# Decoder layer: the feed-forward as float32r halves over pairs of sequences, cross biases in the copies, normalisations on VectorE

## Chip, cores, metric

The kernel runs on the 8 cores of one Trainium2 chip. Every core computes 4 of the 32 sequences (128 tokens of 256 features each) with its own copy of the weights; the cores exchange nothing. The metric is the device time in microseconds (us) of the slowest core.

## Reference

Each of three sublayers adds its result to x and normalises (mean and variance over the 256 features, no scale). Cut to what matters:

```python
x = _layernorm(x + _L0_attn_ref(x, w_qkv, w_proj))     # 16 heads of 16, q and k RMS-normed, softmax over 128 keys,
                                                       # the part of y along its own value removed, then w_proj
x = _layernorm(x + _L0_xattn_ref(x, ctx, ctx, Wq, bq, Wk, bk, Wv, bv))  # scores inside blocks of 8 tokens only
wg, wu, wd = (w.astype(f32) / 127 for w in (w_gate, w_up, w_down))      # integers of -127..127, 256 to 768 to 256
x = _layernorm(x + einsum('bsh,dh->bsd', silu(x @ wg.T) * (x @ wu.T), wd))
```

## The kernel before

A sequence is one tile t (0 to 3) of 128 tokens. The five engine programs (SyncE issues all DMAs; ScalarE, GpSimd, VectorE, TensorE) are written out by hand, call after call, at the end of each block, and semaphores tie them together; nothing reorders them. PSUM is one tensor `ps` of 8 banks, and tables at the top (QKV_BANK, X_BANK, GU_BANKS, DOWN_BANK) say which bank a stage uses.

Self-attention of a tile: `qkv`; on ScalarE `square`, on VectorE `sum_squares`, `roots` (12 short operations for the inverse root) and `normalise`; q and k are split in float16 halves (`stack_hi`, `q_lo` on GpSimd, `k_lo`); `turn_stacks` transposes them, `turned_q` and `turned_k` copy them out, `scores`, `exps`, `weighted_values`, `yt_out`, `turn_yt`, `remove_value`, `turn_y`, `y_feat`, `proj`, `residual1` with `statistics`, then on GpSimd `rstd1` and on ScalarE `norm1`.

Cross-attention: `key` and `value` take two tiles p at a time from the context; `query` one tile. All three add their bias by a further matmul of 2 rows (high and low part of the bias against ones). `key_out` and `value_out` copy on ScalarE; SyncE spreads the keys (8 DMAs) and takes the values through DRAM (2 stores, 16 loads) so that `cross_scores` and `cross_values` can work by 32-token groups. `cross_scores` begins with one matmul over the whole bank (4 rows of contraction, 128x512) that puts -1e30 outside the blocks, then 8 column-tiled matmuls. `cross_max`, `cross_exp`, `turn_weights`, `weights_out`, `cross_values`, `residual2`, `rstd2`, `norm2` follow.

Feed-forward, for a tile t and a third m of the hidden units: `turn_x2`, `x2_feat`; `gate_up(t, m)` makes 8 float32 products of 128 columns (helper `products`, L795) into one bank of GU_BANKS, `gate` applies Silu on ScalarE, `hidden` multiplies on VectorE, `down(t, m)` (L1031) adds 2 products of 256 columns to DOWN_BANK. `gate_up` number k waits for `hidden` k-2. A float32 product stands as two matmuls and two weight loads in the trace. `weights_float` turns the integer weights into float32 in place. `residual3`, `rstd3` (GpSimd: L507 variance plus eps, L508 minus mean, L511 power -1/2, L515 shift) and `norm3` (ScalarE, L409) end a tile, and SyncE stores it.

## Time and profile before

| | us |
|---|---|
| median of 3 runs | 109.55 (109.27 to 111.2) |
| the profiled execution | 110.11 |
| its span, slowest core (6) | 108.1 |
| spans of the 8 cores | 105.2 to 108.1 |
| mean granted TensorE clock of the cores | 0.980 to 0.999 |

The span runs from a core's first to its last instruction; 2.0 us of the execution lie around it. TensorE is busy for 91% of the span, VectorE for 55%, ScalarE for 51%, GpSimd for 29%. Busy time of matmuls is a union of overlapping records, so a stretch in which TensorE is always busy may still hold work at different rates; the start times of neighbouring rows tell the rate.

### The profile page before, as it was taken

How to read it: one execution, taken by the hardware profiler on the slowest of the kernel's cores; microseconds unless marked ns; L12 is line 12 of the kernel's file. 1: busy time of each engine (PE TensorE's matmuls, PEld its weight loads, DVE VectorE, ACT ScalarE, POOL GpSimd, SP SyncE). 2: the span in 40 equal slices, each digit the busy share in tenths (PEclk: the TensorE clock that was granted, in tenths of full speed). 3: DMA queues.
4: the chain of work that ended last, by engine and by line, in shares of the span. 5: the costliest groups of instructions: out<-in, count | busy, mean ns of one | idle time of the engine just before them, and what ended most of it. 6: DMA issues, size and time to landing. Idle time of an engine off the chain costs nothing.

```text
span 108.1 us, 2295 instructions; the slowest of 8 cores (105.2 to 108.1 us)
## 1 busy us (share of the span) xinstructions
PE 98.3 (91%) x884; PEld 72.7 (67%) x884; DVE 59.5 (55%) x149; ACT 55.6 (51%) x92; POOL 31.6 (29%) x75
## 2 busy tenths in 40 slices
PE   5769999999999899799999999999999999999900
PEld 2134656665686568575775689976999799999700
DVE  3913288976789858858679354403671445115130
ACT  4011446963875999957842566662198122211602
POOL 6999003027004404204333040400400048001340
PEclk9999999999999999999999999999999999999999
DMA  2999999100016576434100000000000000000211
GB/s 55 157 302 282 316 339 353 42 0 0 3 20 101 79 273 226 64 53 68 35 0 6 3 0 0 6 0 0 0 6 0 0 0 0 6 0 0 78 67 49
DMA packets 7474, 8.08 MB, mean 75 GB/s; under 512 B 2852, under 2 KB 6438, under 8 KB 7464
## 3 DMA queue, kind: packets, MB, share of 16 engines
q1 hardware_dynamic: 7464, 7.94, 27.1%
q8 instruction: 7, 0.11, 0.5%
q14 instruction: 3, 0.02, 0.1%
HBM read 6.33 MB, written 1.08 MB: 69 GB/s over the span
## 4 chain that ended last, share of the span: by engine, by line
PE 85%; DMA 5%; DVE 3%; ACT 2%; POOL 1%; issue 1%; SPq 0%; POOLq 0%
PE ps L795 41%; PE ps L1031 10%; PE ps L810 9%; DMA wqkv<-in_w_qkv 5%; PE ps L811 4%; PE ps L970 4%; PE ps L830 3%; PE ps L871 2%; PE ps L989 2%; PE ps L847 2%; PE ps L880 2%; PE ps L978 2%; PE ps L964 1%; PE ps L909 1%; PE ps L1001 1%; PE ps L886 1%
## 5 line engine op out<-in xcount | busy, mean ns | idle before, releaser
L507 POOL TENSOR_SCALAR ve<-mv 128x1 f32<-128x1 f32 x12 | 2.7, 228 | 49.7 <-DVE mv L673 49.5
L718 DVE SCALAR_TENSOR_TENSOR hf<-ps,silu 128x256 f32<-128x256 f32 x12 | 5.1, 423 | 19.5 <-ACT silu L404 19.5
L795 PE MATMUL ps<-x2f,wgate 128*128 128x128 f32 x96 | 13.0, 278 | 0.0
L404 ACT ACTIVATE silu<-ps 128x256 f32<-128x256 f32 x12 | 4.6, 383 | 15.8 <-PE ps L795 15.7
L795 PE MATMUL ps<-x2f,wup 128*128 128x128 f32 x96 | 12.7, 275 | 0.0
L795 PEld LDWEIGHTS ps<-x2f,wgate 128*128 128x128 f32 x96 | 12.0, 192 | 1.0 <-issue 0.4
L810 PE MATMUL ps<-wqkv,x_in 128*128 128x512 f32 x16 | 10.6, 748 | 1.6 <-DMA wqkv<-in_w_qkv 1.6
L795 PEld LDWEIGHTS ps<-x2f,wup 128*128 128x128 f32 x96 | 11.7, 192 | 0.0
L1031 PE MATMUL ps<-wdown,hf 128*128 128x256 f32 x48 | 11.6, 382 | 0.0
L500 POOL TENSOR_TENSOR q_stack<-qk_n,q_stack 128x512 f16<-128x512 f32 x4 | 4.8, 1203 | 20.5 <-ACT q_stack L294 20.5
L1031 PEld LDWEIGHTS ps<-wdown,hf 128*128 128x128 f32 x48 | 8.6, 190 | 1.0
L310 ACT ACTIVATE e<-ps 128x1024 f32<-128x1024 f32 x8 | 8.2, 1023 | 1.4 <-PE ps L847 1.2
L811 PEld LDWEIGHTS ps<-wqkv,x_in 128*128 128x128 f32 x16 | 3.6, 227 | 5.2 <-issue 5.2
L561 POOL MEMSET k_heads<- 128x8192 f32 x1 | 6.9, 6916 | 0.0
L282 ACT ACTIVATE squares<-ps 128x768 f32<-128x768 f32 x4 | 3.2, 811 | 7.0 <-PE ps L811 7.0
L511 POOL TENSOR_TENSOR rstd<-ve,minus_half 128x1 f32<-128x1 f32 x12 | 6.8, 569 | 0.0
L589 DVE TENSOR_REDUCE sums<-squares 128x48 f32<-128x768 f32 x4 | 3.8, 948 | 4.8 <-ACT squares L282 4.8
L810 PEld LDWEIGHTS ps<-wqkv,x_in 128*128 128x128 f32 x16 | 3.7, 241 | 3.2 <-issue 2.5
L811 PE MATMUL ps<-wqkv,x_in 128*128 128x256 f32 x16 | 5.7, 443 | 0.0
L795 PE MATMUL ps<-x1f,wxq 128*128 128x128 f32 x32 | 5.7, 300 | 0.0
L671 DVE BATCH_NORM_STATS2 st<-x_tok 128x6 f32<-128x256 f32 x12 | 5.1, 428 | 0.4
L500 DVE TENSOR_TENSOR k_stack<-qk_n,k_stack 128x512 f16<-128x512 f32 x4 | 4.4, 1095 | 1.0 <-ACT k_stack L294 1.0
(108 smaller groups left out, 188.9 us busy)
## 6 DMA issues: line engine op xcount, KB each, us to landing
wqkv<-in_w_qkv SPq DMA_DIRECT2D x2, 384.0 KB, 5.3
wgate<-in_w_gate SPq DMA_DIRECT2D x1, 768.0 KB, 8.0
wup<-in_w_up SPq DMA_DIRECT2D x1, 768.0 KB, 9.2
wdown<-in_w_down SPq DMA_DIRECT2D x1, 768.0 KB, 5.6
v_scratch<-v_tok SPq DMA_DIRECT2D x2, 272.0 KB, 4.5
v_heads<-v_scratch SPq DMA_DIRECT2D x16, 34.0 KB, 2.1
x_in<-in_x_feat SPq DMA_DIRECT2D x4, 128.0 KB, 5.2
ctx_in<-in_ctx_feat SPq DMA_DIRECT2D x4, 128.0 KB, 7.3
```

Source lines behind the costliest of these rows:

```text
L310: act.activation(e32[:, t % 2, half, :], ps[:, S_BANK:S_BANK + 2, :].rearrange("p b n -> p (b n)"), ACT.Exp, scale=SCORE_SCALE).then_inc(s ...
L404: act.activation(silu[:, k % 2, :], ps[:, GU_BANKS[k % 2], 0:MP * P], ACT.Silu, scale=DEQUANT)\
L500: return eng.tensor_tensor(stack[:, t % 2, :, lo, :], src, stack[:, t % 2, :, hi, :], ALU.subtract)
L511: pool.tensor_tensor(rstd[n - 1][:, t:t + 1], ve[n - 1][:, t:t + 1], minus_half[:, :], ALU.pow)\
L561: pool.memset(k_heads[:, :, :, :, :], 0.0).then_inc(sem("k_zero"), 1)
L671: dve.bn_stats(st[n - 1][:, t, :], src).then_inc(sem(f"st{n}"), 1)
L718: dve.scalar_tensor_tensor(flat(hf[t % 2][:, MP * m:MP * (m + 1), :]), ps[:, GU_BANKS[k % 2], MP * P:2 * MP * P], DEQUANT * DEQUANT, silu[ ...
L795: i = pe.matmul(dst, lhs, rhs, start=n == 0, stop=n == len(parts) - 1)
L810: pe.matmul(ps[:, b, :], lhs, wqkv[:, c, 0:2 * D], start=first, stop=last)
L811: mm = pe.matmul(ps[:, b + 1, 0:D], lhs, wqkv[:, c, 2 * D:3 * D], start=first, stop=last)
L970: i = pe.matmul(ps[rows, X_BANK[t], c * D:(c + 1) * D], xq[:, t % 2, c, rows], k_heads[:, c, t, :, rows], start=False, stop=c == C - 1)
L1031: i = pe.matmul(ps[:, DOWN_BANK[t % 2], 0:D], hf[t % 2][:, j, :], wdown[:, j, :], start=j == 0, stop=j == M - 1)
```

## The change

- **Feed-forward.** Tiles 0, 1 are pair u = 0 and tiles 2, 3 pair u = 1. x2 is split in two float32r tensors, `x2_hi` (ScalarE's copy) and `x2_lo` (VectorE: x2 minus `x2_hi`), and so is the hidden vector: `hidden` writes `hidden_f`, `hidden_top` (ScalarE) copies it to `hid_hi`, `hidden_rest` (VectorE) writes the difference to `hid_lo`. `gate_up(u, m)` now has m = 0 to 5 and 8 float32r matmuls of 256 columns, `down(u, m)` 4 of them. The weights are float32r, converted by `weights_float` from separate integer buffers `raw`, which lie over other tensors; the third lies over `wqkv` and its load waits for `qkv_done`.
- **Biases.** The bias matmuls of `key`, `value` and `query` are gone. `key_out` is two ScalarE activations with a bias each; `value_out` and `query_out` move from ScalarE to VectorE and add there. The biases are loaded spread over the partitions by three DMAs that now stand behind `load_wproj` in SyncE's queue.
- **Mask.** The mask product is made as four matmuls of 32 output rows, over 128 rows of contraction.
- **Normalisations.** `norm1`, `norm2`, `norm3` move from ScalarE to VectorE as one operation (x minus mean, times 1/deviation), and GpSimd makes only the variance plus eps and its power.
- **Orders.** All engine programs are written anew: `key` and `value` of p = 0 behind `qkv(1)`, tiles 0 and 1 side by side from `turn_x1` on, and the DMA order.

```diff
             def load_bias():
-                for row in range(2):
-                    sp.dma_start(bias_raw[row:row + 1, 0:D], b_q).then_inc(sem("bias_raw"), 16)
-                    sp.dma_start(bias_raw[row:row + 1, D:3 * D], b_kv).then_inc(sem("bias_raw"), 16)
+                sp.dma_start(bias_v[:, :], b_kv[:, D:2 * D].to_broadcast([P, D])).then_inc(sem("bias"), 16)
+                for n, row in enumerate((b_q, b_kv[:, 0:D])):
+                    sp.dma_start(bias_qk[:, n, :], row.rearrange("o (c p) -> p (o c)", p=P),
+                                 allow_slow_non_contiguous=True).then_inc(sem("bias"), 16)
...
-                name, w = FFN_WEIGHTS[n]
-                sp.dma_start(flat(w[:, :, :]).bitcast(I32), (w_gate, w_up, w_down)[n].rearrange("p c o -> p (c o)"))\
-                    .then_inc(sem(f"raw_{name}"), 16)
+                if n == 2:
+                    sp.wait_ge(sem("qkv_done"), NT)
+                sp.dma_start(raw[n][:, :], (w_gate, w_up, w_down)[n].rearrange("p c o -> p (c o)"))\
+                    .then_inc(sem(f"raw_{FFN_WEIGHTS[n][0]}"), 16)
...
+                act.wait_ge(sem("bias"), 48)
                 act.wait_ge(sem("k_t_done"), p + 1)
-                act.activation(k_t_in[:, :, 2 * p:2 * p + 2, :], ps[:, KEY_BANK[p], :].rearrange("p (c t k) -> p c t k", c=C, t=2),
-                               ACT.Copy).then_inc(sem("k_t_out"), 1)
...
             def x2_feat(t):
                 act.wait_ge(sem("x2_turned"), t + 1)
-                if t >= 2:
-                    act.wait_ge(sem("gu_done"), MG * (t - 1))
-                act.activation(flat(x2f[:, t % 2, :, :]), ps[:, DOWN_BANK[t % 2], D:2 * D], ACT.Copy).then_inc(sem("x2_feat"), 1)
...
+            def hidden_top(u, m):
+                k = M * u + m
+                act.wait_ge(sem("hidden"), k + 1)
+                if u >= 1 and m < M - 1:
+                    act.wait_ge(sem("down_step"), (M - 1) * (u - 1) + m + 1)
+                elif u >= 1:
+                    act.wait_ge(sem("down_done"), 2 * u)
+                act.activation(hid_hi[:, m, :, :].rearrange("p t k -> p (t k)"), hidden_f[:, k % 2, :], ACT.Copy)\
+                    .then_inc(sem("hid_hi"), 1)
...
+            def normal(n, t, x):
+                dve.wait_ge(sem(f"rstd{n}"), t + 1)
+                return dve.tensor_scalar(x, x, mv[n - 1][:, t, 0:1], rstd[n - 1][:, t:t + 1], ALU.subtract, ALU.mult)
...
+            def x2_rest(t):
+                dve.wait_ge(sem("x2_hi"), t + 1)
+                dve.tensor_tensor(x2_lo[:, t // 2, :, t % 2, :], x2_turned(t), f32(x2_hi[:, t // 2, :, t % 2, :]), ALU.subtract)\
+                    .then_inc(sem("x2_lo"), 1)
...
+            def hidden(u, m):
+                k = M * u + m
                 dve.wait_ge(sem("silu"), k + 1)
-                if t >= 2:
-                    dve.wait_ge(sem("down_done"), t - 1)
-                dve.scalar_tensor_tensor(flat(hf[t % 2][:, MP * m:MP * (m + 1), :]), ps[:, GU_BANKS[k % 2], MP * P:2 * MP * P],
+                if k >= 2:
+                    dve.wait_ge(sem("hid_lo"), k - 1)
+                dve.scalar_tensor_tensor(hidden_f[:, k % 2, :], ps[:, GU_BANKS[k % 2], 2 * P:4 * P],
                                          DEQUANT * DEQUANT, silu[:, k % 2, :], ALU.mult, ALU.mult).then_inc(sem("hidden"), 1)
+            def hidden_rest(u, m):
+                k = M * u + m
+                dve.wait_ge(sem("hid_hi"), k + 1)
+                dve.tensor_tensor(hid_lo[:, m, :, :].rearrange("p t k -> p (t k)"), hidden_f[:, k % 2, :],
+                                  f32(hid_hi[:, m, :, :]).rearrange("p t k -> p (t k)"), ALU.subtract).then_inc(sem("hid_lo"), 1)
...
+            def value_out(p):
+                dve.wait_ge(sem("bias"), 48)
+                if p == 0:
+                    dve.wait_ge(sem("consts"), 2)
+                dve.wait_ge(sem("v_done"), p + 1)
+                dve.tensor_tensor(v_tok[:, 2 * p:2 * p + 2, :, 0:DH],
+                                  ps[:, VALUE_BANK[p], :].rearrange("p (t h d) -> p t h d", t=2, h=H),
+                                  heads(bias_v[:, :]).unsqueeze(1).to_broadcast([P, 2, H, DH]), ALU.add).then_inc(sem("v_tok"), 1)
+            def query_out(t):
+                dve.wait_ge(sem("xq_done"), t + 1)
+                if t >= 2:
+                    dve.wait_ge(sem("x_scored"), t - 1)
+                dve.tensor_tensor(xq[:, t % 2, :, :], ps[:, X_BANK[t], D:2 * D].rearrange("p (c t) -> p c t", c=C),
+                                  bias_qk[:, 0, :].unsqueeze(2).to_broadcast([P, C, P]), ALU.add).then_inc(sem("xq_out"), 1)
...
                 for n in range(C):
                     out_of = slice(n * P, (n + 1) * P)
-                    i = products([(bias[:, out_of], ones[:, :])]
-                                 + [(wxq[:, c, out_of], x1f[:, t % 2, c, :]) for c in range(C)],
+                    i = products([(wxq[:, c, out_of], x1f[:, t % 2, c, :]) for c in range(C)],
                                  ps[:, X_BANK[t], D + n * P:D + (n + 1) * P])
...
-                pe.matmul(ps[:, X_BANK[t], :], off_block[:, :, :, :].rearrange("b g n k -> b (g n k)"),
-                          own_block[:, :, :].rearrange("b n k -> b (n k)").unsqueeze(1).to_broadcast([GB, H, G]),
-                          start=True, stop=False)
+                for g in range(NG):
+                    pe.matmul(ps[G * g:G * (g + 1), X_BANK[t], :], off_block[:, g, :, :].rearrange("b n k -> b (n k)"),
+                              own_block[:, :, :].rearrange("b n k -> b (n k)").unsqueeze(1).to_broadcast([P, H, G]),
+                              start=True, stop=False)
                 for c in range(C):
...
                 for n, w in enumerate((wgate, wup)):
-                    for j in range(MP):
-                        units, at = slice((MP * m + j) * P, (MP * m + j + 1) * P), (MP * n + j) * P
-                        i = products([(w[:, c, units], x2f[:, t % 2, c, :]) for c in range(C)],
-                                     ps[:, GU_BANKS[k % 2], at:at + P])
+                    i = products([(w[:, c, units], x[:, u, c, :, :]) for c in range(C) for x in (x2_hi, x2_lo)],
+                                 ps[:, GU_BANKS[k % 2], 2 * n * P:2 * (n + 1) * P])
                 i.then_inc(sem("gu_done"), 1)
...
+            def down(u, m):
+                if u == 0 and m == 0:
                     pe.wait_ge(sem("w_float"), len(FFN_WEIGHTS))
...
-                    i = pe.matmul(ps[:, DOWN_BANK[t % 2], 0:D], hf[t % 2][:, j, :], wdown[:, j, :], start=j == 0, stop=j == M - 1)
-                if m == MG - 1:
-                    i.then_inc(sem("down_done"), 1)
+                if m == 0 and u >= 1:
+                    pe.wait_ge(sem("ffn_added"), 2 * u)
+                pe.wait_ge(sem("hid_lo"), M * u + m + 1)
+                for t in range(2):
+                    for part in (hid_hi, hid_lo):
+                        i = pe.matmul(ps[:, DOWN_BANK[t], 0:D], part[:, m, t, :], wdown[:, m, :],
+                                      start=m == 0 and part is hid_hi, stop=m == M - 1 and part is hid_lo)
+                    if m == M - 1:
+                        i.then_inc(sem("down_done"), 1)
+                if m < M - 1:
+                    i.then_inc(sem("down_step"), 1)
```

The three programs at the places that the prediction speaks of. TensorE, from the turned weights of the cross-attention to the second step of the feed-forward, before (`x2f` is x2 by features, `p_t` the softmax weights):

```order
L978 MATMUL ps<-identf,x_exp 128x128 x4
L795 MATMUL ps<-x2f,wgate 128x128 x4
L795 MATMUL ps<-x2f,wup 128x128 x4
L989 MATMUL ps<-v_heads,p_t 32x68 x16
L795 MATMUL ps<-x2f,wgate 128x128 x4
L795 MATMUL ps<-x2f,wup 128x128 x4
```

The same place of the changed kernel (one `gate_up` written out):

```order
L1015 MATMUL ps<-identf,x_exp 128x128 x4
L838 MATMUL ps<-x_hi,wgate 128x256
L838 MATMUL ps<-x_lo,wgate 128x256
L838 MATMUL ps<-x_hi,wgate 128x256
L838 MATMUL ps<-x_lo,wgate 128x256
L838 MATMUL ps<-x_hi,wup 128x256
L838 MATMUL ps<-x_lo,wup 128x256
L838 MATMUL ps<-x_hi,wup 128x256
L838 MATMUL ps<-x_lo,wup 128x256
L1026 MATMUL ps<-v_heads,p_t 32x68 x16
```

Before, this stands when only tile 0 has reached the feed-forward; in the changed kernel `turn_x1`, `query` and `cross_scores` of all four tiles stand ahead of it.

VectorE of the changed kernel, between the second `normalise` and the copy of the first turned q:

```order
L599 TENSOR_TENSOR qk_n_66<-ps,rs_3_84 128x512
L734 TENSOR_TENSOR v_tok_107<-ps,bias_v_57 128x32x16
L561 TENSOR_REDUCE sums_78<-squares_65 128x48
L613 COPY q_t_69<-ps 128x1024
L482 TENSOR_TENSOR k_stack_68<-qk_n_66,k_stack_68 128x32x16
```

The second row is `value_out(0)`, which stood on ScalarE and waits for the three bias DMAs; the first `turned_q` is queued behind it.

SyncE of the changed kernel, the loads around the biases:

```order
L222 DMA raw_121<-in_w_gate 128x1536
L194 DMA x_tok<-in_x_rows 128x256
L213 DMA wproj<-in_w_proj 128x512
L204 DMA bias_v<-in_b_kv 128x256
L206 DMA bias_qk<-in_b_q 128x2x1
L206 DMA bias_qk<-in_b_kv 128x2x1
L236 DMA v_scratch<-v_tok 128x2x272
L197 DMA ctx_in<-in_ctx_feat 128x256
L236 DMA v_scratch<-v_tok 128x2x272
```

The biases stood fourth in the queue and are now behind 3.8 MB of loads, and the last context tile is now behind the store of the first values.

## Rows read from the trace of the kernel before

**Rows 1.** The page: busy us of each engine; the chain that ended last, by line

```profile
PE 98.3 (91%) x884; PEld 72.7 (67%) x884; DVE 59.5 (55%) x149; ACT 55.6 (51%) x92; POOL 31.6 (29%) x75
...
PE ps L795 41%; PE ps L1031 10%; PE ps L810 9%; DMA wqkv<-in_w_qkv 5%; PE ps L811 4%; PE ps L970 4%; PE ps L830 3%; PE ps L871 2%; PE ps L989 2%; PE ps L847 2%; PE ps L880 2%; PE ps L978 2%; PE ps L964 1%; PE ps L909 1%; PE ps L1001 1%; PE ps L886 1%
```

**Rows 2.** Windows: stretch, length, busy PE PEld DVE ACT POOL, PEclk, DMA share, GB/s

```profile
12.50:30.00 17.50, 17.50 (x90) 10.98 (x89) 13.86 (x44) 11.30 (x19) 3.93 (x4) 1.00 0.38 134
63.00:103.00 40.00, 39.74 (x382) 35.57 (x380) 15.25 (x41) 18.02 (x34) 7.56 (x26) 1.00 0.03 8
```

**Rows 3.** Timeline, TensorE in the feed-forward: start, length, rows merged (xcount)

```profile
99.12 1.06 PE L795 MATMUL ps<-x2f,wup 128*128 128x128 f32 x8
...
100.02 2.75 PE L1031 MATMUL ps<-wdown,hf 128*128 128x256 f32 x12
```

**Rows 4.** Timeline, TensorE around biases (`ones,bias`) and the scores of tile 1

```profile
22.33 0.38 PE L795 MATMUL ps<-ones,bias 2*128 2x256 f32 x1
22.64 1.13 PE L795 MATMUL ps<-ctx_in,wxkv 128*128 128x256 f32 x4
23.70 0.40 PE L847 MATMUL ps<-q_t,k_t 64*128 64x128 f16 x8
...
34.52 0.40 PE L847 MATMUL ps<-q_t,k_t 64*128 64x128 f16 x8
...
45.52 0.32 PE L795 MATMUL ps<-ones,bias 2*128 2x128 f32 x1
45.77 0.71 PE L795 MATMUL ps<-x1f,wxq 128*128 128x128 f32 x4
46.41 0.32 PE L795 MATMUL ps<-ones,bias 2*128 2x128 f32 x1
```

**Rows 5.** Line L795, its forms: count, ns min/median/max, first and last start

```profile
L795 PEld LDWEIGHTS ps<-x2f,wup x96: 192/192/192, 64.2 to 99.8; 128*128 128x128 f32 x96
L795 PE MATMUL ps<-x2f,wup x96: 275/275/275, 64.3 to 99.9; 128*128 128x128 f32 x96
...
L795 PE MATMUL ps<-ctx_in,wxkv x16: 379/379/483, 21.3 to 29.6; 128*128 128x256 f32 x16
...
L795 PE MATMUL ps<-ones,bias x12: 321/322/379, 21.0 to 71.2; 2*128 2x128 f32 x8, 2*128 2x256 f32 x4
```

**Rows 6.** Groups, VectorE: busy us, mean ns of one, idle before

```profile
L627 DVE TENSOR_TENSOR qk_n<-ps,rs 128x512 f32<-128x512 f32 x4 | 2.8, 689 | 0.1
...
L708 DVE TENSOR_TENSOR x_tok<-x_tok 128x256 f32<-128x256 f32 x4 | 1.7, 425 | 0.1
...
L600 DVE TENSOR_SCALAR mean_sq<-sums 128x32 f32<-128x32 f32 x2 | 0.3, 174 | 0.0
```

**Rows 7.** Groups, ScalarE

```profile
L404 ACT ACTIVATE silu<-ps 128x256 f32<-128x256 f32 x12 | 4.6, 383 | 15.8 <-PE ps L795 15.7
...
L404 ACT ACT_TABLE_LOAD x2 | 2.6, 1283 | 0.0
...
L388 ACT ACTIVATE x_tok<-x_tok,shift,rstd 128x256 f32<-128x256 f32 x4 | 2.4, 599 | 0.9 <-POOL shift L515 0.9
```

**Rows 8.** Timeline, cross scores of tile 2 and the first `gate_up`

```profile
61.06 0.38 PE L964 MATMUL ps<-own_block,off_block 4*128 4x512 bf16 x1
61.37 1.07 PE L970 MATMUL ps<-k_heads,xq 128*32 128x256 f32 x16
...
63.28 1.16 PE L795 MATMUL ps<-x2f,wgate 128*128 128x128 f32 x8
```

**Rows 9.** Timeline, the end of the kernel

```profile
102.81 0.42 DVE L724 TENSOR_TENSOR x_tok<-ps,x_tok 128x256 f32<-128x256 f32 x1 [1.75 <-PE ps L1031]
...
104.00 0.23 POOL L507 TENSOR_SCALAR ve<-mv 128x1 f32<-128x1 f32 x1 [2.99 <-DVE mv L673]
...
105.42 0.60 ACT L409 ACTIVATE x_tok<-x_tok,shift,rstd 128x256 f32<-128x256 f32 x1 [3.35 <-POOL shift L515]
```

**Rows 10.** The page: GB/s in 40 slices of 2.7 us

```profile
GB/s 55 157 302 282 316 339 353 42 0 0 3 20 101 79 273 226 64 53 68 35 0 6 3 0 0 6 0 0 0 6 0 0 0 0 6 0 0 78 67 49
```

More of the change, by code:

```diff
@@ L460, in _ @@
+            x1_feat(3)
+            weights_float(1)
             x2_feat(0)
-            weights_out(1)
+            x2_feat(1)
             cross_exp(2)
+            weights_out(2)
+            cross_exp(3)
             gate(0, 0)
-            norm1(3)
-            x1_feat(3)
             gate(0, 1)
+            weights_out(3)
+            hidden_top(0, 0)
+            hidden_top(0, 1)
             weights_float(2)
-            weights_out(2)
-            norm2(1)
-            query_out(3)
-            x2_feat(1)
@@ L472, in _ @@
             gate(0, 2)
+            gate(0, 3)
+            hidden_top(0, 2)
+            hidden_top(0, 3)
+            gate(0, 4)
+            x2_feat(2)
+            x2_feat(3)
+            gate(0, 5)
+            hidden_top(0, 4)
+            hidden_top(0, 5)
             gate(1, 0)
-            norm2(2)
-            cross_exp(3)
             gate(1, 1)
-            x2_feat(2)
-            weights_out(3)
+            hidden_top(1, 0)
+            hidden_top(1, 1)
             gate(1, 2)
-            gate(2, 0)
@@ L952, in value @@
                     at = (t % 2) * D
-                    i = products([(ones[:, :], bias[:, 2 * D:3 * D])] + [(ctx_in[:, t, c, :], wxkv[:, c, D:2 * D]) for c in range(C)],
+                    i = products([(ctx_in[:, t, c, :], wxkv[:, c, D:2 * D]) for c in range(C)],
                                  ps[:, VALUE_BANK[p], at:at + D])
@@ L1051, in _ @@
             turn_stacks(0)
-            key(0)
+            qkv(3)
             scores(0, 0)
-            qkv(3)
+            value(1)
             scores(0, 1)
@@ L1107, in _ @@
-            down(0, 0)
-            cross_values(2)
             turn_x2(1)
             cross_scores(3)
+            turn_weights(2)
+            gate_up(0, 0)
+            cross_values(2)
+            gate_up(0, 1)
+            turn_weights(3)
+            cross_values(3)
+            gate_up(0, 2)
+            gate_up(0, 3)
+            down(0, 0)
+            down(0, 1)
+            gate_up(0, 4)
+            turn_x2(2)
+            turn_x2(3)
+            gate_up(0, 5)
+            down(0, 2)
@@ L1111, in _ @@
             gate_up(1, 0)
-            down(0, 1)
-            down(0, 2)
             gate_up(1, 1)
-            turn_x2(2)
+            down(0, 3)
             gate_up(1, 2)
-            turn_weights(3)
+            down(0, 4)
+            down(0, 5)
+            gate_up(1, 3)
+            gate_up(1, 4)
+            gate_up(1, 5)
             down(1, 0)
             down(1, 1)
-            cross_values(3)
             down(1, 2)
-            gate_up(2, 0)
-            gate_up(2, 1)
-            gate_up(2, 2)
```

375 lines of the change are left out of this document (173 added, 202 removed).

## Prediction, made before the changed kernel was run

> **What bounds the kernel now.** I read the chain of work that ended last first. Its lines with more than 1% are nearly all TensorE's: L795, the helper of all float32 products, holds 41% of the span and L1031, `down`, 10% [rows 1]. Then the windows by stage: from 63 to 103 us TensorE is busy for 39.74 of 40 us, while VectorE is busy for 15.25 and ScalarE for 18.02 [rows 2]. So in the last 40 us every matmul that goes saves its time. From 12.5 to 30 us TensorE is busy throughout too, but VectorE is at 13.86 of 17.5 us [rows 2]: what TensorE saves there soon waits for VectorE. The granted clock is 1.00 in both stretches, the 2.4 GHz level.
>
> The rate of the matmuls comes from start times, not from lengths. Eight records of `gate_up` start between 99.12 and 100.02 us, 0.112 us each; the 12 of `down` take 2.75 us less the overhang of the last, 0.215 us each [rows 3]. A float32 product is two records, so each record takes two cycles a column (128 columns: 107 ns; 256: 213 ns).
>
> **The feed-forward.** It has 192 records of 128 columns and 48 of 256: 192 x 0.112 + 48 x 0.215 = 31.8 us. The change makes 96 + 48 = 144 float32r matmuls of 256 columns. What one costs is the question on which everything hangs. The trace has float32r matmuls, the biases: one record each, and their length grows from 322 to about 379 ns between 128 and 256 columns, 57 ns, where float32 records grow from 275 to 379, 104 ns [rows 5]. So float32r takes one cycle a column: 107 ns for 256. Its weights still are 4 bytes wide: a load shows 192 ns, and where it is not hidden a float32 matmul is 104 ns longer (483 against 379) [rows 5], so a load occupies some 107 ns. In the stream of [rows 3] a load of 107 ns hides under a matmul of 107 ns, with 0.112 us from start to start. A float32r stream has the same two numbers, so I take **0.112 us**: 144 x 0.112 = 16.1 us, a saving of **15.7 us**. Bounds: nothing shown is below 0.112. Above: loads not hidden, 0.107 + 0.107 = 0.214. And the isolated bias matmul holds TensorE 0.31 us (22.33 to 22.64) [rows 4]; I read 0.10 of that as the load and 0.10 as a change of mode, since the change from float32 to float16 costs as much: 1.06 us from 22.64 to 23.70 for four matmuls of 0.215, 0.20 over [rows 4]. Between float32r and float32r there is no change of mode.
>
> The Trainium skill speaks against this choice: TensorE: Matmul & The Clock Gate, The mechanism (under Part 3), says that a weight load overlaps a running matmul only when it goes to other row groups. By that rule each matmul here, all on 128 rows, would take 0.214 us, and the feed-forward 30.8 us instead of 16.1. The rows of [rows 3] disagree with it: loads and matmuls on the same 128 rows together take 0.112 us.
>
> **The biases.** In a value or key a bias matmul costs 0.31 us and the float32 group behind it 0.20 us of changed mode and open load [rows 4]; two of each per call, 1.0 us, four calls: 4.0 us. In a query the pair is 0.25 us plus 0.19 (45.77 to 46.41 is 0.64, of which 4 x 0.112 is work) [rows 4]; one such change stays, so 0.7 us each, 2.7 for four. **6.7 us** of TensorE in all.
>
> **The mask.** Before, 512 columns in one matmul, 0.31 us to the next row (61.06 to 61.37). Four that write different 32 rows run side by side if they behave as the 16 cross-score records of 256 columns, which take 1.0 us together, 0.062 each instead of 0.213 [rows 8]. So nothing; if they ran one after another, 3 x 0.21 x 4 tiles = 2.6 us more, of which I keep the half for the range.
>
> **What is added elsewhere.** VectorE: `hidden_rest` 12 x 0.425 and `x2_rest` 4 x 0.425 (two tensors, 256 columns), `query_out` 4 x 0.425, `value_out` 2 x 0.69 [rows 6]. The normalisations: no row has this form at 256 columns; they lie between 0.17 us (tensor_scalar, 32 columns) and 0.425 (two tensors, 256) [rows 6]; I take 0.32, nearer the wide one, 12 times. With that VectorE goes from 59.5 [rows 1] to about 73 us. ScalarE loses 12 normalisations of 0.6 and two table loads of 1.28 (all exponentials now stand before the first Silu) and gains 12 `hidden_top` between 0.38 and 0.60 [rows 7]: it gets less. A step of `gate_up` and `down` is 12 x 0.112 = 1.35 us of TensorE against 0.85 of VectorE (2 x 0.425) and 0.77 to 0.98 of ScalarE, so TensorE still sets the pace in the middle of the feed-forward. GpSimd makes two operations instead of four for each rstd.
>
> **The waits that come in.** TensorE's last matmul ended at 102.8 [rows 9]. Less 15.7 and 6.7 that is **80.4**, if nobody waits. But a half-idle VectorE was the cover for much of it. I walked the four programs call by call with the durations above and those of the same calls in the groups view:
> - First third. `normalise(0)` now stands behind `sum_squares(1)`, `turned_q(0)` behind `value_out(0)` and `sum_squares(2)`, `value(1)` on TensorE behind `v_out` of all four tiles. The first scores come at 24.5 to 25 (before 23.70), the scores of tile 1 at 32.7 instead of 34.52 [rows 4]. Of 4.0 us saved 1.8 are left: 2.2 lost.
> - Middle. All four tiles now pass `turn_x1`, `query` and most of the cross-attention before the first `gate_up`, which I find at 64.9 (before 63.28, for tile 0 alone [rows 8]). The chain there is residual, GpSimd's rstd, norm, transpose, copy, query, `query_out`, scores, max.
> - Feed-forward. Left from 64.9: cross values and weights of the last tiles and `turn_x2`, 2.7 us, and the 16.1. One gap stands out: `cross_values(3)` needs `weights_out(3)`, which ScalarE does after `cross_exp(3)`, the Silu table load (1.28) and two gates: 1.7 us. 64.9 + 2.7 + 16.1 + 1.7 = **85.4**.
> - End. Before, 108.1 - 102.8 = 5.3 us. Now `down_done` of tiles 2 and 3 come 0.2 us apart, so two residuals of 1.1 us stand in a row; GpSimd's and the scaling's parts save 0.4 + 0.3 us (no shift, 0.32 instead of 0.60). 5.3 + 1.1 - 0.7 = **5.7**.
>
> Span 85.4 + 5.7 = 91.1, and 2.0 around it: 93.1 on the scale of the profiled execution, which is 0.5 above the median of the runs. I add 1.4 for the handovers between engines (0.04 each on some 35 of them), most of which I left out, and forecast **94.0 us** against 109.55.
>
> **The bias load** is hidden if it lands by 22 us, when `value_out(0)` comes to the head of VectorE. Ahead of it stand 3.84 MB; the slices add up to 3.9 MB by 16 us and 4.9 by 19 [rows 10]. It lands near 19: 3 us to spare, and if it came at 25, 3 us would be lost one for one, since `turned_q(0)` is queued behind it.
>
> **The rivals.**
> - *A, loads not hidden under float32r* (0.214 us each). For it: no two float32r stand in a row in the trace. Against it: [rows 3]. The feed-forward is 30.8 us: 64.9 + 2.7 + 30.8 (the gaps vanish behind it) + 5.7 + 2.0 = 106.1.
> - *B, slower than before*: each float32r matmul costs as the isolated one, 0.31 us. 64.9 + 2.7 + 44.6 + 7.7 = 119.9. It decides from (109.55 - 75.3) / 144 = 0.238 us each. Against it: the 0.10 us of changed mode also stands between float32 and float16, where types differ.
> - *C, VectorE takes over*: 73 us of work in 91 leaves it idle 20%, and dependent operations do not pack. If the middle stage and the feed-forward each lose 2 to 3 us more, 97.5 to 101.
> - *D, a lower granted clock* in the denser feed-forward or after TensorE's new gaps. The cores' means are 0.980 to 0.999 and both stretches 1.00 [rows 2]; a 3 us stretch at the 1.2 GHz level would lose 1.5, the whole feed-forward at it 16. I take 98 for one such stretch and its followers. The Trainium skill's same page, Seeing it yourself (under Part 1), tells of a limiter that takes a die to 13/16 of the clock when three of its cores run dense matmuls; by that 16.1 us would become 19.8. No row before shows it, with eight cores busy.
> - *E, better than forecast*: fewer of the waits, 88 to 90.5. The floor is 80.4 + 5.7 + 2.0 = 88.1.
> - *F, the bias DMAs late*: 97.
>
> **Chances.** Forecast (90.5 to 97) 0.62; A 0.07; B 0.03; C 0.14; D 0.05; E 0.05; F 0.04. Range 89.5 to 101: leaves out A, B and the rim of E. About 2% is what a measurement of this kernel can tell from no change: faster by over 2% 0.93, within 0.04 (half of A), slower 0.03.
>
> **What would show it.** Feed-forward rows of 8 float32r in 0.90 us (right), 1.7 (A), 2.5 (B). No bias rows; scores of tile 1 near 32.7; the first `gate_up` near 65; TensorE's waits for ScalarE and VectorE between 5 and 8 us in sum; VectorE near 73 us busy. Wrong would be: rows of 1.7 us, `value_out` released by a DMA, a PEclk under 1.00 after 13 us.

## Result and the profile after

| | before | after |
|---|---|---|
| the profiled execution | 110.11 | 93.16 us |
| its span, slowest core | 108.1 | 91.3 us |
| spans of the 8 cores | 105.2 to 108.1 | 89.6 to 91.3 us |
| ratio of the times | | 0.851 [0.845, 0.857] |

The change makes the kernel faster by 15%: it takes 93.2 and 93.3 us, where 94.0 us was forecast. In some executions, of any of these kernels, cores show a lower granted clock, mostly near 0.83, and take longer, so times, spans and ratios here are of executions (in windows, of cores) without that, and the plain median of the changed kernel's runs, 97.15 us, is no measure of it.

The page after, with the rows that answer to [rows 1]:

```profile
PE 76.3 (84%) x784; PEld 55.7 (61%) x784; DVE 69.5 (76%) x182; ACT 48.3 (53%) x85; POOL 27.5 (30%) x48
...
PE 46%; DVE 23%; ACT 12%; issue 6%; DMA 5%; POOL 2%; POOLq 1%; SPq 0%
PE ps L838 18%; PE ps L1068 6%; PE ps L853 5%; DMA x_in<-in_x_feat 5%; DVE rs_u L587 3%; PE ps L1007 3%; DVE rs L590 2%; DVE st L643 2%; PE ps L854 2%; PE ps L873 2%; DVE sums L561 2%; DVE rs_sq L585 2%; ACT k_t L314 2%; ACT squares L295 2%; DVE qk_n L599 2%
```

L838 is the helper `products` now and L1068 `down`: from 51% of the span to 24%. VectorE holds 23% of the chain. The windows by stage, with the columns of [rows 2]:

```profile
12.50:30.00 17.50, 14.89 (x83) 10.34 (x82) 15.05 (x51) 10.51 (x16) 2.90 (x3) 1.00 0.42 104
30.00:50.00 20.00, 18.43 (x292) 13.30 (x291) 15.96 (x38) 15.04 (x23) 6.54 (x9) 1.00 0.49 69
50.00:63.00 13.00, 11.33 (x155) 7.60 (x157) 11.55 (x32) 5.50 (x10) 3.31 (x8) 1.00 0.47 136
63.00:86.00 23.00, 21.51 (x240) 19.78 (x233) 19.54 (x54) 14.89 (x34) 3.36 (x8) 1.00 0.02 5
```

In the first stage TensorE was busy for all of the 17.5 us before [rows 2] and is now idle for 2.6. In the feed-forward it is idle for 1.5 of 23 us, although VectorE works for 19.5 of them. The granted clock stays at 1.00 in all four. One step of the feed-forward in the timeline, TensorE alone:

```profile
70.67 0.28 PE L838 MATMUL ps<-x_hi,wgate 128*128 128x256 f32 x1
70.79 0.28 PE L838 MATMUL ps<-x_lo,wgate 128*128 128x256 f32 x1
...
71.61 0.28 PE L1068 MATMUL ps<-wdown,hid_hi 128*128 128x256 f32 x1
...
72.53 0.28 PE L838 MATMUL ps<-x_hi,wgate 128*128 128x256 f32 x1
```

Eight float32r matmuls of 256 columns from 70.67 to 71.61 and eight more to 72.53: 1.86 / 16 = 0.116 us each. The landmarks of the walk, the end, and TensorE's longest waits, all on core 6:

```profile
32.66 0.40 PE L890 MATMUL ps<-q_t,k_t 64*128 64x128 f16 x8 [0.57 <-ACT k_t L314]
...
64.97 0.36 PE L838 MATMUL ps<-x_hi,wgate 128*128 128x256 f32 x1
...
69.01 0.31 PE L1026 MATMUL ps<-v_heads,p_t 128*32 128x68 f32 x5 [0.69 <-ACT p_t L373]
...
85.34 0.28 PE L1068 MATMUL ps<-wdown,hid_lo 128*128 128x256 f32 x1
85.42 0.42 DVE L723 TENSOR_TENSOR x_tok<-ps,x_tok 128x256 f32<-128x256 f32 x1 [0.19 <-PE ps L1068]
...
88.49 0.41 DVE L650 TENSOR_SCALAR x_tok<-x_tok,mv,rstd 128x256 f32<-128x256 f32 x1 [0.53 <-POOL rstd L491]
```

```profile
PE ps L873 <- DVE k_stack L482: 1.7, 1, 1.7
...
PE ps L838 <- ACT v_one L297: 0.8, 1, 0.8
PE ps L952 <- DVE x_tok L689: 0.7, 1, 0.7
PE ps L1026 <- ACT p_t L373: 0.7, 1, 0.7
```

**Comparing like with like.** The slowest core is a poor pair: its first matmuls ran at another clock level before and after. The first `qkv` records on core 6 before, on core 0 before, and on core 6 after:

```profile
6.45 2.05 PE L810 MATMUL ps<-wqkv,x_in 128*128 128x512 f32 x2 [1.61 <-DMA wqkv<-in_w_qkv]
...
11.70 1.39 PE L810 MATMUL ps<-wqkv,x_in 128*128 128x512 f32 x2
```

```profile
5.91 1.10 PE L810 MATMUL ps<-wqkv,x_in 128*128 128x512 f32 x2 [1.07 <-DMA wqkv<-in_w_qkv]
```

```profile
5.97 2.08 PE L853 MATMUL ps<-wqkv,x_in 128*128 128x512 f32 x2 [1.14 <-DMA x_in<-in_x_feat]
...
8.70 1.33 PE L853 MATMUL ps<-wqkv,x_in 128*128 128x512 f32 x2
```

A pair that takes 2.05 us instead of 1.02 runs at half the rate, so by its length at the 1.2 GHz level. Before, core 6 stayed there into the pair at 11.70; after, into the one at 8.70; core 0 before never was there. The granted clock does not show it. It reads 1.00 (third number from the end) over such a stretch of core 6 before:

```profile
8.00:12.40 4.40, 4.40 (x8) 2.36 (x7) 1.01 (x1) 0.94 (x2) 3.04 (x1) 1.00 0.95 288
```

So the lengths of the rows have to be read beside it. The windows below take the core with the shortest span of each kernel, from 12.5 us to its last matmul: first core 0 before, then core 3 after.

```profile
12.50:99.60 87.10, 85.19 (x857) 66.41 (x855) 51.08 (x133) 50.57 (x86) 20.30 (x52) 1.00 0.23 57
```

```profile
12.50:83.80 71.30, 65.47 (x760) 50.71 (x760) 60.23 (x162) 44.98 (x80) 16.09 (x28) 1.00 0.32 71
```

TensorE has 19.7 us less work and 3.9 us more idle time (1.9 before, 5.8 after); 19.7 - 3.9 = 15.8 us, and the spans differ by 105.2 - 89.6 = 15.6. The experiments split both numbers. "Least cores" below means the shortest span of any core: 89.6 us for the changed kernel, 105.2 to 105.5 for the one before.

### The profile page after: what moved, and what is told of

Its sections match the earlier page's. It is cut to its first block, busy times and chain, and to the rows that moved or that the text cites. A ratio compares the mean times of both kernels' runs of the same rounds, so it can differ in the third digit from the quotient of the medians.

```text
span 91.3 us, 2086 instructions; the slowest of 8 cores (89.6 to 91.3 us)
## 1 busy us (share of the span) xinstructions
PE 76.3 (84%) x784; PEld 55.7 (61%) x784; DVE 69.5 (76%) x182; ACT 48.3 (53%) x85; POOL 27.5 (30%) x48
## 4 chain that ended last, share of the span: by engine, by line
PE 46%; DVE 23%; ACT 12%; issue 6%; DMA 5%; POOL 2%; POOLq 1%; SPq 0%
PE ps L838 18%; PE ps L1068 6%; PE ps L853 5%; DMA x_in<-in_x_feat 5%; DVE rs_u L587 3%; PE ps L1007 3%; DVE rs L590 2%; DVE st L643 2%; PE ps L854 2%; PE ps L873 2%; DVE sums L561 2%; DVE rs_sq L585 2%; ACT k_t L314 2%; ACT squares L295 2%; DVE qk_n L599 2%
## 5 line engine op out<-in xcount | busy, mean ns | idle before, releaser
L482 POOL TENSOR_TENSOR q_stack<-qk_n,q_stack 128x512 f16<-128x512 f32 x4 | 5.1, 1275 | 17.5 <-ACT q_stack L307 17.5
L650 DVE TENSOR_SCALAR x_tok<-x_tok,mv,rstd 128x256 f32<-128x256 f32 x12 | 5.1, 433 | 2.5 <-POOL rstd L491 2.4
L838 PE MATMUL ps<-x_hi,wgate 128*128 128x256 f32 x24 | 6.7, 301 | 0.0
L838 PE MATMUL ps<-x_lo,wgate 128*128 128x256 f32 x24 | 6.2, 280 | 0.0
L838 PE MATMUL ps<-x_lo,wup 128*128 128x256 f32 x24 | 6.2, 280 | 0.0
L838 PE MATMUL ps<-x_hi,wup 128*128 128x256 f32 x24 | 6.1, 278 | 0.0
L1068 PE MATMUL ps<-wdown,hid_hi 128*128 128x256 f32 x24 | 5.8, 280 | 0.0
L1068 PE MATMUL ps<-wdown,hid_lo 128*128 128x256 f32 x24 | 5.8, 280 | 0.0
L710 DVE SCALAR_TENSOR_TENSOR hidden_f<-ps,silu 128x256 f32<-128x256 f32 x12 | 4.9, 418 | 1.2 <-ACT silu L387 0.8
L398 ACT ACTIVATE hid_hi<-hidden_f 128x256 fp32r<-128x256 f32 x12 | 4.8, 416 | 1.1 <-DVE hidden_f L710 1.0
L717 DVE TENSOR_TENSOR hid_lo<-hidden_f,hid_hi 128x256 fp32r<-128x256 f32 x12 | 4.8, 417 | 0.5 <-ACT hid_hi L398 0.3
```

What stands on the lines that cost most here:

```text
L482: return eng.tensor_tensor(stack[:, t % 2, :, lo, :], src, stack[:, t % 2, :, hi, :], ALU.subtract)
L650: return dve.tensor_scalar(x, x, mv[n - 1][:, t, 0:1], rstd[n - 1][:, t:t + 1], ALU.subtract, ALU.mult)
L838: i = pe.matmul(dst, lhs, rhs, start=n == 0, stop=n == len(parts) - 1)
L1068: i = pe.matmul(ps[:, DOWN_BANK[t], 0:D], part[:, m, t, :], wdown[:, m, :], start=m == 0 and part is hid_hi, stop=m == M - 1 and part is h ...
```

## Experiments

**1. The feed-forward in float32.** The changed kernel, one product at the old rate in place of two at the new, in `gate_up` (shown) and in `down`.

```diff
-        wgate, wup = (place(name, [P, C, HID], F32R) for name in ("wgate", "wup"))
+        wgate, wup = (place(name, [P, C, HID], F32) for name in ("wgate", "wup"))
...
-                    i = products([(w[:, c, units], x[:, u, c, :, :]) for c in range(C) for x in (x2_hi, x2_lo)],
+                    i = products([(w[:, c, units], x[:, u, c, :, :]) for c in range(C) for x in (x2_hi,)],
```

> The changed kernel with its feed-forward in float32: weights, x2 and the hidden vector are float32 tensors, the products with the low halves are gone (the low half is still computed by VectorE, and is zero). So every call, copy, order and wait of the changed kernel stays, and only 144 float32r matmuls of 256 columns become 72 float32 products, 144 records of 256 columns. Theory (the rate of float32r, one cycle a column, brings most of the gain): 0.215 us a record instead of 0.116, 14.3 us more TensorE work, of which the gaps of the feed-forward take up 1: a profiled execution of 106 us, ratio to the kernel before 0.96. Rival (the new orders, pairs and the freed ScalarE bring the gain): under 97 us.

Measured: 106.1 to 107.0 us, ratio to before 0.964 [0.955, 0.972], least cores 103.3: 13.7 us over the changed kernel. Core 6, four records and the stretch to the last matmul:

```profile
81.22 1.03 PE L838 MATMUL ps<-x_hi,wgate 128*128 128x256 f32 x4
82.09 1.03 PE L838 MATMUL ps<-x_hi,wup 128*128 128x256 f32 x4
```

```profile
12.50:97.70 85.20, 79.33 (x760) 60.75 (x760) 60.78 (x162) 44.94 (x80) 15.92 (x28) 1.00 0.28 62
```

Four records in 0.87 us, 0.217 each, against 0.116. TensorE's work is 13.9 us more, its idle time 5.9 against 5.8. So the rate of the feed-forward's matmuls is worth 13.7 us, all of it on the path, as the theory had it.

**2. What sets 0.116 us: columns or the load?** `gate_up` in halves of 128 columns, so twice as many matmuls with half the columns.

```diff
-                    i = products([(w[:, c, units], x[:, u, c, :, :]) for c in range(C) for x in (x2_hi, x2_lo)],
-                                 ps[:, GU_BANKS[k % 2], 2 * n * P:2 * (n + 1) * P])
+                    for t in range(2):
+                        i = products([(w[:, c, units], x[:, u, c, t, :]) for c in range(C) for x in (x2_hi, x2_lo)],
+                                     ps[:, GU_BANKS[k % 2], (2 * n + t) * P:(2 * n + t + 1) * P])
```

> The changed kernel with each float32r matmul of gate_up on 256 columns split in two of 128 (one for each tile of the pair), same sums: 192 matmuls instead of 96. It tells what sets the 0.116 us. Theory (a weight load of 4-byte weights holds 0.107 us and sets the pace, hidden behind a matmul of the same length): each still takes 0.11 to 0.12 us, gate_up doubles, 96 x 0.115 = 11 us more TensorE work, some 10 us on the time: ratio 0.94. Rival (the streaming of the columns sets it): 0.06 us each, no change, 0.85.

Measured: 102.9 to 103.3 us, ratio 0.934 [0.928, 0.940], least cores 99.3, 9.7 us more, where the theory had some 10 and the rival none. The timeline of core 1:

```profile
76.12 0.28 PE L838 MATMUL ps<-x_hi,wgate 128*128 128x128 f32 x1
...
77.57 0.27 PE L838 MATMUL ps<-x_lo,wup 128*128 128x128 f32 x1
77.68 0.52 PE L1036 MATMUL ps<-identf,x_tok 128*128 128x128 f32 x3
```

From 76.12 to 77.68 stand 14 matmuls, 0.111 us each. Half the columns save 0.005 us: at 128 columns something other than the columns sets the pace, and the weight load of four-byte weights is what is left. That this is the load is inferred; no run had a cheaper load. If it is, load and columns cost nearly the same at 256 columns, and the change's form loses next to nothing to either.

**3. The bias matmuls.** First in the kernel before, where they are only left out (`query` shown; the biases are missing from the result):

```diff
-                    i = products([(bias[:, out_of], ones[:, :])]
-                                 + [(wxq[:, c, out_of], x1f[:, t % 2, c, :]) for c in range(C)],
+                    i = products([(wxq[:, c, out_of], x1f[:, t % 2, c, :]) for c in range(C)],
```

> The kernel before without the bias matmuls of key, value and query (left out: the three biases of the cross-attention). Theory: 16 float32r matmuls and the changes of mode behind them are gone, 6.7 us of TensorE by the rows; in the kernel before TensorE hardly waited, but from 12 to 50 us VectorE is close behind it, so 3 to 5 us are kept: ratio 0.96. Rival (TensorE bound everywhere): the whole 6.7 us, 0.94. Other rival (VectorE sets the pace of the first half already): under 2 us, 0.985 or more.

Measured: 107.1 and 108.4 us beside 109.9 to 111.0 for the kernel before, 2.8 us between the means and a little under the 3 to 5 expected; the least cores go from 105.5 to 101.3, 4.2 us. Then put back in the changed kernel, as products with zeros, the real biases staying in the copies:

```diff
-                    i = products([(wxq[:, c, out_of], x1f[:, t % 2, c, :]) for c in range(C)],
+                    i = products([(none[:, out_of], ones[:, :])] + [(wxq[:, c, out_of], x1f[:, t % 2, c, :]) for c in range(C)],
```

> The changed kernel with bias matmuls put back on TensorE: 16 float32r matmuls of 2 rows, whose bias operand is zero, while the copies still add the biases. So the bias cost on TensorE alone is back, at the changed kernel's orders. Theory (in the first half VectorE and ScalarE, not TensorE, set the pace of the changed kernel): of the 6.7 us of added work about half shows, 3 to 4 us, ratio 0.88. Rival (TensorE bound): all of it, 6.7 us, 0.91. Other rival: under 1.5 us.

Measured: 97.1 and 97.8 us, ratio 0.882 [0.873, 0.891], least cores 93.8, 4.2 us more. Core 6:

```profile
12.50:88.60 76.10, 71.36 (x776) 53.53 (x775) 61.71 (x166) 45.85 (x82) 15.57 (x28) 1.00 0.29 64
```

TensorE's work grows by 5.9 us and its idle time shrinks by 1.1. The 6.7 us of the prediction were 0.8 too many, and of the 5.9 some 1.7, over a quarter, cost no time.

**4. Who delays the first scores?** The 1.7 us wait of `turn_stacks(0)` for `k_stack` is the longest. Its cause was taken to be VectorE's order: `k_lo(0)`, which writes `k_stack`, stands behind `roots(1, 1)`, and `normalise(0)` behind `sum_squares(1)`. Both were moved ahead.

```diff
+            normalise(0)
             sum_squares(1)
-            normalise(0)
+            k_lo(0)
             roots(1, 1)
-            k_lo(0)
```

> The changed kernel with VectorE's first calls in the order of the kernel before: normalise(0) ahead of sum_squares(1), k_lo(0) ahead of roots(1). In the changed kernel TensorE stands 1.7 us before the first turn_stacks, released by VectorE's k_stack. Theory (VectorE's order there is on the path, since qkv(3), the last squares and the last roots follow from it): the wait of 1.7 us goes, the last squares come 1.3 us earlier, 1 us or a little more on the time: cores' spans near 89.5 instead of 90.5. Rival (VectorE's total work decides, a gap closed at one place opens at the next): under 0.3 us.

Measured: ratio 0.855 [0.844, 0.866], least cores 89.6: nothing gained on these, and the ratio, known to 1.2 us, shows no gain either. The median core stands at 89.8 to 90.4 us against 90.3 and 90.7; as the cores that begin at half the rate change from one execution to the next, that decides nothing. Core 6, TensorE:

```profile
17.20 0.61 PE L873 MATMUL ps<-identh,q_stack 128*128 128x128 f16 x8
...
20.21 1.10 PE L853 MATMUL ps<-wqkv,x_in 128*128 128x512 f32 x2 [1.95 <-issue]
...
22.96 0.40 PE L890 MATMUL ps<-q_t,k_t 64*128 64x128 f16 x8
```

```profile
19.42 0.69 DVE L599 TENSOR_TENSOR qk_n<-ps,rs 128x512 f32<-128x512 f32 x1
```

`turn_stacks(0)` starts without a wait, and `qkv(3)` behind it waits 1.95 us instead. The second row is VectorE's `normalise(1)`, which reads the bank that `qkv(3)` writes: it ends at 20.11, and `qkv(3)` starts at 20.21. The first scores come at 22.96 us, in the changed kernel's core 3 at 22.94. The theory fell; the rival, that VectorE's work up to there sets the time in whatever order, held. The cores of the changed kernel say the same: on core 3 `turn_stacks(0)` waits only 0.6 us for `k_stack`, but TensorE has waited 1.0 us for the load of `wxkv` before it, 1.6 in sum where core 6 has 1.7. A second try added the loads of the context and put `key(1)` in the place of `value(1)`:

```diff
+            load_ctx(3)
             load_bias()
             store_values(0)
-            load_ctx(3)
...
             scores(0, 0)
+            key(1)
+            scores(0, 1)
             value(1)
-            scores(0, 1)
-            key(1)
```

> The kernel of the run with normalise(0) first, and beside it the last context tile loaded ahead of the biases and of the store of the first values, and key(1) ahead of value(1) on TensorE, so that TensorE has work while ScalarE makes v_out of the last tile (a wait of 0.84 us in the changed kernel). Theory: another 0.4 to 0.8 us off, cores' spans near 89. Rival: the same as the run with normalise(0) first alone.

Measured: ratio 0.857 [0.841, 0.873], least cores 89.6. Nothing again. The scores of tile 1 on core 7:

```profile
30.92 0.40 PE L890 MATMUL ps<-q_t,k_t 64*128 64x128 f16 x8 [1.49 <-ACT k_t L314]
```

The wait of 0.84 us for `v_out` is gone and the one for ScalarE's `k_t` has grown from 0.57 to 1.49: these scores come at 30.9 us as in the changed kernel. ScalarE in turn had waited 2.0 us for VectorE's `normalise(2)`, which needs the squares of `qkv(3)`, and `qkv(3)` waits for `normalise(1)`. The chain through VectorE sets the time here, though VectorE itself stands idle in it once, for 1.5 us on core 3 of the changed kernel.

**5. The normalisations.** Back on ScalarE in the changed kernel, with the two GpSimd operations that they need (`norm1` to `norm3` called in ScalarE's program at the matching places):

```diff
+                act.activation(x, x, ACT.Identity, bias=shift[n - 1][:, t:t + 1],
+                               scale=rstd[n - 1][:, t:t + 1]).then_inc(sem(done), 1)
...
-                return dve.tensor_scalar(x, x, mv[n - 1][:, t, 0:1], rstd[n - 1][:, t:t + 1], ALU.subtract, ALU.mult)
```

> The changed kernel with the twelve normalisations back on ScalarE (activation with scale and shift, GpSimd makes four operations again), each just ahead of the copy that follows it. VectorE loses 12 x 0.43 us of work, ScalarE gains 12 x 0.60, and each normalisation that is on the path grows by 0.4 (GpSimd) + 0.17 (ScalarE). Theory (the latency of a normalisation is on the path some four to six times, VectorE's relief pays part of it): 1 to 2.5 us slower, cores' spans 91.5 to 93. Rival (VectorE is the bound, 76% busy): faster, spans under 90.

Measured: 96.3 to 97.6 us, ratio 0.886 [0.875, 0.896], least cores 93.7: 4.1 us more, above the 1 to 2.5 expected. Core 3, the stretch and the waits:

```profile
12.50:87.10 74.60, 65.53 (x758) 50.31 (x756) 57.22 (x152) 50.10 (x90) 19.93 (x48) 1.00 0.29 66
```

```profile
PE ps L959 <- ACT x_tok L404: 2.4, 3, 1.2
...
PE ps L1043 <- ACT x_tok L404: 1.0, 1, 1.0
```

TensorE's work is the same to 0.1 us and its idle time grows from 5.8 to 9.1: four of the eight `turn_x1` and `turn_x2` wait, 3.4 us in all, for the normalisations; 0.8 more are in the tail behind the last matmul. The same move alone, in the kernel before:

> The kernel before with its twelve normalisations on VectorE in the changed kernel's form (GpSimd two operations instead of four), each placed behind a VectorE call that leaves it time. Theory (in the kernel before TensorE has other work while a normalisation is made, so only the end gains, 0.4 us of GpSimd and 0.17 of the operation, and one wait of 0.6 us): 1 us faster, ratio 0.99. Rival (the normalisations are worth as much there as in the changed kernel, 4.1 us): 0.96.

Its edit is the converse of the last, in that kernel's functions. Measured: 109.4 and 109.7 us beside 109.2 to 110.6, least cores 105.5 against 105.2: no gain. On core 0 the tail behind the last matmul is 0.8 us shorter, about as expected, but TensorE is idle for 0.8 us more; it now waits 1.0 us for VectorE's `y_tok`, where it was 0.2.

**6. The mask as one matmul**, in the changed kernel.

```diff
-                for g in range(NG):
-                    pe.matmul(ps[G * g:G * (g + 1), X_BANK[t], :], off_block[:, g, :, :].rearrange("b n k -> b (n k)"),
...
+                pe.matmul(ps[:, X_BANK[t], :], off_block[0:GB, :, :, :].rearrange("b g n k -> b (g n k)"),
...
```

> The changed kernel with the mask product made as one matmul of 128 output rows over 4 rows of contraction, as before. In the traces the one matmul takes 0.31 us to the next row, the four take 0.23. Theory: 4 x 0.08 = 0.3 us slower at the most, not to be told from no change. Rival (the four side by side save a change of the array's mode that delays more): 1 us.

Measured: ratio 0.843 [0.834, 0.851], least cores 89.8. Core 0:

```profile
44.70 0.38 PE L1000 MATMUL ps<-own_block,off_block 4*128 4x512 bf16 x1
45.01 0.85 PE L1006 MATMUL ps<-k_heads,xq 128*32 128x256 f32 x12
```

0.31 us to the next row, as in [rows 8]; four of 32 rows take 0.22 (on core 3 from 44.68 to 44.90). The difference is 0.4 us in four tiles at most and can't be told in the times. The rival, 1 us for the one matmul, is out: neither the ratio (0.851 for the changed kernel) nor the least cores (89.6) show such a loss.

**7. The orders alone.** Edits 1, 3 and 5 together: the new orders, the pairs and the low halves stay.

> The changed kernel with three of its parts undone together: feed-forward products in float32, bias matmuls (with a zero operand) back on TensorE, normalisations on ScalarE. What is left of the change is the orders, the pairs, the copies that add biases and the low halves that VectorE still computes. On undisturbed cores the three parts alone cost 13.8, 4.5 and 4.1 us against the changed kernel's 89.6. If they add up: a span of 112 us, slower than before (105.2 on the fastest core), ratio 1.06: the new orders by themselves lose. Rival (they overlap: where TensorE is busy with bias matmuls and float32, waits for a normalisation vanish): 106 to 109, ratio 1.01 to 1.03.

Measured: 116.1 us three times, ratio 1.055 [1.048, 1.062], least cores 111.5. Core 3:

```profile
12.50:105.00 92.50, 85.17 (x774) 62.81 (x772) 58.33 (x155) 50.25 (x91) 19.10 (x48) 1.00 0.25 56
```

The single undoings add up: 13.7 + 4.2 + 4.1 = 22.0 us, and 89.6 + 22.0 = 111.6. TensorE's work, 85.17 us, is that of the kernel before (85.19), but it is idle for 7.3 us instead of 1.9, and the tail behind its last matmul is 6.4 us instead of 5.4. Without its three gains the rest of the change makes the kernel 5% slower. Whether the faster feed-forward would do better in the old orders was not run.

**8. Are those waits VectorE's low halves?** The 16 subtractions were left out, in the changed kernel (where TensorE multiplies the high halves twice, so that its work stays) and in experiment 7. The low part is then missing from the computation of the first.

```diff
-                pe.wait_ge(sem("hid_lo"), M * u + m + 1)
+                pe.wait_ge(sem("hid_hi"), M * u + m + 1)
...
-            x2_rest(0)
...
-            hidden_rest(0, 0)
```

> The changed kernel with VectorE's 16 subtractions that make the low halves left out (x2_lo, hid_lo are not computed); TensorE multiplies the high halves twice in their place, so its 144 float32r matmuls stay. This leaves the low part out of the computation. It takes 16 x 0.42 = 6.7 us of work from VectorE, and one step of VectorE (0.42 us) from each of the chains gate, hidden, hidden_top, hidden_rest, down. Theory: TensorE is busy for 21.5 of 23 us in the feed-forward, so VectorE's work there is nearly all hidden: 0 to 1.2 us less, span of the undisturbed cores 88.4 to 89.6 against 89.6, ratio to before 0.84 to 0.85. Rival (VectorE has taken over): 2 to 4 us less, ratio 0.82 or lower.

> The run e9 (new orders and pairs alone, with the feed-forward in float32, bias matmuls with a zero operand and the normalisations on ScalarE) without VectorE's 16 subtractions; the low halves are used by no matmul there. What is left beside the orders is ScalarE's copy of the hidden vector. Theory: of the 6.4 us that e9 stands over the kernel before (111.6 against 105.2 us on undisturbed cores) most is waits that the orders make, so 0.5 to 1.5 us less than e9, span 110 to 111. Rival: the low halves' work on VectorE makes the waits, so 3 to 6 us less, span 105.5 to 108.5.

Measured: the first 92.6 us (one execution, so there is no ratio) with least cores at 89.7; the second 113.7 and 115.2 us with least cores at 111.5. Neither moves the least cores. Core 0 of the second:

```profile
12.50:105.00 92.50, 85.07 (x773) 62.77 (x771) 52.58 (x139) 50.19 (x91) 18.99 (x48) 1.00 0.26 57
```

VectorE has 5.7 us less to do there and TensorE is idle just as long, where 0.5 to 1.5 us less had been expected. The subtractions are free in both. TensorE's waits in experiment 7, core 3, begin with:

```profile
PE ps L963 <- ACT x_tok L406: 1.8, 2, 1.2
...
PE ps L1049 <- ACT x_tok L406: 1.0, 1, 1.0
```

So 2.8 us are for the normalisations of ScalarE. From 12.5 us on the list adds up to 7.1 of the 7.3 us, and the rest are mostly copies between the stages (`v_one` 0.8, `p_t` 0.7 and seven of 0.5 us and less). None is for the hidden vector or its copy, and from 85 to 105 us TensorE is busy throughout. That leaves out ScalarE's copy of the hidden vector; it is the orders, with the pairs that need them, that make TensorE wait. These two can't be had apart.

## Why the prediction was right, and where it was not

1. **The rate (16.1 us for 144 matmuls).** Right in its mechanism, shown by experiments 1 and 2. The size was slightly off: 0.116 us and not 0.112, so 16.7 us. The saving, 15.7 by the working, is 13.9 us of TensorE's work in experiment 1. Of the 1.8 us between them 0.6 is the rate and 0.6 the pairs in float32 (144 records of 0.217 = 31.2 us, where 31.8 were removed); the last 0.6 fits changes of type, since the first float32r matmul of a group takes 0.20 us to the next start (64.97 to 65.17) and a group stands behind each `turn_weights`, `cross_values` and `turn_x2` of this stage. The step "between float32r and float32r there is no change of mode" holds, but groups border on others. Rivals A and B are out. The Trainium skill, TensorE: Matmul & The Clock Gate, The mechanism (under Part 3), has loads overlap only when they go to other row groups; here load and matmul on the same 128 rows take 0.116 us together, so the measurement decides against that rule for this stream.
2. **The biases (6.7 us).** Mis-sized: 5.9 us of work, 4.2 of time. "Of 4.0 us saved 1.8 are left" in the first third looks right by core 6 (34.52 to 32.66 [rows 4]), but 1.2 us of that is the later rise of the clock before. The scores of tile 1 on core 0 before, on core 3 after, and on core 3 in experiment 7, which has the new orders with the biases put back:

```profile
31.55 0.40 PE L847 MATMUL ps<-q_t,k_t 64*128 64x128 f16 x8
```

```profile
30.90 0.40 PE L890 MATMUL ps<-q_t,k_t 64*128 64x128 f16 x8 [0.57 <-ACT k_t L314]
```

```profile
32.98 0.40 PE L901 MATMUL ps<-q_t,k_t 64*128 64x128 f16 x8 [0.20 <-ACT k_t L317]
```

   So about 3.3 of the 4.0 us are lost there, not 2.2. The new orders alone make these scores 1.4 us later, and of the 4.0 us of biases 2.1 are then won. Experiment 4 shows the chain through VectorE as what bounds that stage. One cause of its length is in the timeline of core 6 after, VectorE and then GpSimd, where an operation of 0.19 us takes 1.17:

```profile
17.21 1.17 DVE L587 SCALAR_TENSOR_TENSOR rs_u<-rs_sq,mean_sq 128x32 f32<-128x32 f32 x1
18.42 0.55 DVE L590 SCALAR_TENSOR_TENSOR rs<-rs_u,rs 128x32 f32<-128x32 f32 x1
19.00 0.19 DVE L585 TENSOR_TENSOR rs_sq<-rs 128x32 f32<-128x32 f32 x1
```

```profile
17.18 1.16 POOL L482 TENSOR_TENSOR q_stack<-qk_n,q_stack 128x512 f16<-128x512 f32 x1 [6.45 <-ACT q_stack L307]
```

   The long operation ends 0.04 us after GpSimd's. The prediction gave these operations their usual length. But the kernel before pays for the same meeting in another place, with `k_stack` at 1.24 us where 0.69 is usual (core 0):

```profile
15.46 1.24 DVE L500 TENSOR_TENSOR k_stack<-qk_n,k_stack 128x512 f16<-128x512 f32 x1 [0.36 <-ACT k_stack L294]
```

   So of the 1.3 us that it adds after, 0.8 are new.
3. **The normalisations.** The step "I take 0.32" was wrong: 0.433 us, as long as an operation on two tensors.

```profile
L650 DVE TENSOR_SCALAR x_tok<-x_tok,mv,rstd 128x256 f32<-128x256 f32 x12 | 5.1, 433 | 2.5 <-POOL rstd L491 2.4
```

   The larger miss is that the move was given a gain of only 0.3 + 0.4 us, in the tail. It is worth 4.1 us in the changed kernel (experiment 5), since with the tiles side by side TensorE waits at four of the eight transposes behind a slower normalisation. The walk could hold all the same, as it followed the new programs step by step; only the account of where the time is won lacked it.
4. **The mask.** "So nothing" held: the four run side by side, in 0.22 us against 0.31.
5. **The walk.** Scores of tile 1 at 32.66 us (32.7), first `gate_up` at 64.97 (64.9), last matmul at 85.34 (85.4), tail to 91.3 of 6.0 (5.7). So close a fit is partly luck, offsetting errors: from 64.97 us on the 144 matmuls are 0.6 us dearer and the other rows 0.4, while the gap ahead of `cross_values(3)` is 0.7 us where 1.7 was the step; and the walk began from core 6 before, whose late clock flattered the gain. Like for like 15.6 us of span were gained, the walk said 17.0. With the 1.4 us added for handovers the forecast gain is 15.6 us (109.55 to 94.0) too. No run shows that handovers cost this, so that agreement is luck as well; core 6 came out at 91.3 us, where the walk without them had 91.1.
6. **The bounds.** TensorE's idle time, 5.8 to 7.0 us, is within 5 to 8. Rival C did not occur: the first `gate_up` came where the walk had it, and experiment 8 takes 16 operations from VectorE, nearly all in the feed-forward, and nothing changes. VectorE is busy for 69.5 us, not 73, although its scaling is dearer. The lengths of its operations do add up to 75.5 us, 13.0 more than before (62.5), as the prediction had it to 1 us; but busy time counts overlapping records once, and that takes off 6.0 us after and 3.0 before. `value_out` is not released by a DMA, so F did not occur, but the "3 us to spare" were not there: the last bias DMA is issued at 11.1 us and lands some 8.6 us later on core 3, at 19.7, where `value_out(0)` starts at 19.69; on core 6 it has 1.3 us to spare. The granted clock is 1.00 from 12.5 us on, and as it also reads 1.00 where rows run at half the rate, the starts decide: float32r matmuls follow each other in 0.116 us to the end. D did not occur.
7. **The sign.** Rival B was the only one priced on the other side. Experiment 7 shows a second way there that the prediction did not price: with the old rate in the feed-forward the changed kernel is still 3.6% faster (experiment 1), but without the gains of the biases and the normalisations too it is 5% slower. The rest of the change costs 6.3 us (111.5 against 105.2), which the forecast's sums held only as waits here and there.
